# Tile 0's condition products in quarters of the array, one weight group fetched by row number from SyncE, and a block diagonal of its own for tile 2

## The chip, the cores and the metric

The kernel runs on one core of a Trainium2 chip. The core has TensorE (PE, matmuls; PEld is its weight load), VectorE (DVE), ScalarE (ACT), GpSimd (POOL) and SyncE (SP), each with its own instruction stream, and 16 DMA engines that they share. Engines meet only at semaphores. The metric is the device time of one launch in microseconds (us); less is better.

## What is computed

All arrays are float32; there are 128 conditions of 32 rows, that is 4096 rows of 256.

```python
w = cond_weights[itok]                       # (128, 32, 32), gathered by index
c = einsum('bct,bcd->bdt', x, w)             # one 32x32 matrix for each condition
x = x + linear_attention(c, W_qkv, W_out)    # phi(q), phi(k), cumulative sums over 32 rows
h = x @ W.T + lora(x, adapter index)         # (the adapted input)
x = x + sparse_ffn(h, w_gate, w_up, w_down)  # silu(gate)*up, best 2 of 4, down
```

## The kernel before

The 4096 rows are cut into 8 tiles of 512 rows (`NT`). A tile holds 16 conditions (`BPT`), in 4 groups (`GRP`) of 128 rows, so 4 conditions of 32 rows (`BPG`, `C`) share the 128 partitions of a group. Activations lie transposed: 2 halves (`h`) of 128 partitions by 512 columns. Every large product is three matmuls (`split_product`: lo, cross, hi, lines 401 to 403) on operands that ACT rounds to a "hi" part and DVE subtracts to a "lo" part.

The order on each engine is written out by hand: `head()` fills the pipeline with tiles 0, 1 and 2, then one step a tile follows, ending in `last_step()`. All synchronisation is by explicit semaphores, so an engine that waits holds everything behind it in its list.

The condition products (`cond`, L426) need, for each group, the four 32x32 matrices on the diagonal of a 128x128 operand that is zero elsewhere. There is one such buffer, `bdiag`. For tile 0:

- SP loads the row numbers (`fidx`, L325), the rows of x (`xrow`, L309) and all condition numbers (`cidx`, L327). DVE makes flat row numbers from `fidx` (`frow`, L1601).
- POOL issues four indirect gathers (L370), one a group, into `first_cond` (a view of `silu`), then one for all 128 conditions (L375) into `gathered` (a view of `y`).
- ACT and DVE each copy two of the four diagonal blocks (`first_bdiag`, L791, L1609) once all four groups have landed; ACT (`split_weight`, L759) and DVE (L1179) also split the projection weights, and DVE makes the adapter mask (L1614) ahead of that.
- PE runs `keep_warm` (30 matmuls on an idle operand, L412), then `cond(0)`; ACT (`cond_hi`, L766) and DVE (`cond_lo`, L1186) evict, and `project(0, "k0")` (L401) follows.

For tiles 1 and up the gathered weights go to DRAM (`w_sel`, L334, L335) and come back as diagonal blocks, 4 DMAs a tile (`load_bdiag`, L314), which wait for the previous tile's `cond` to have read `bdiag`. In `head()` PE runs k0, v0, q0, k1, v1 of tile 0, `cond(1)`, q1 of tile 0, k0 and q0 of tile 1, `cond(2)`, k1, q1, v0 of tile 1, `out_proj(0)`, and so on.

Of the kernel before, what the change touches and what calls it, by code (L numbers as in the profile page):

```python
# [13 lines left out]
P = 128  # L14
# [3 lines left out]
def adaln_attn_ffn(  # L18
# [28 lines left out]
    B = cond_idx.shape[0]  # L47
    C = ROWS // B
# [49 lines left out]
    with ctx:  # L98
# [3 lines left out]
        def banks(name):  # L102
            return ctx.enter_context(nc.psum_tensor(name, [P, 2, NT], F32))
# [5 lines left out]
        cidx = sb("cidx", [P, 1], I32)  # L109
# [4 lines left out]
        frow = sb("frow", [P, GRP], I32)  # L114
# [72 lines left out]

        first_cond = silu[:, 0, 0:GRP * C].rearrange("p (g d) -> p g d", g=GRP)
        phi_ahead = sb("phi_ahead", [P, KH, 2, NT])
# [8 lines left out]
        gathered = y[:].rearrange("p h n -> p (h n)")[:, 0:C * C]  # L198
# [7 lines left out]
        gate_ps, up_ps, down_ps, front_ps = (banks(f"{n}_ps") for n in ("gate", "up", "down", "front"))  # L206
        all_ps = [front_ps, gate_ps, up_ps, down_ps]

# [4 lines left out]
        def front_banks(t, *names):  # L213
# [9 lines left out]
        first_cond_in = sem("first_cond_in")  # L223
        first_bdiag_made = sem("first_bdiag_made")
        gather_in = sem("gather_in")
# [3 lines left out]
        qkv_in, wproj_in, gate_in, up_in, wd_in = (sem(f"{n}_in") for n in ("qkv", "wproj", "gate", "up", "wd"))  # L229
# [4 lines left out]
        xrow_in, xrow_ahead_in, bdiag_in, xcol_in = (sem(f"{n}_in") for n in ("xrow", "xrow_ahead", "bdiag", "xcol"))  # L234
# [31 lines left out]
            (raw_wo, wo_hi, wo_lo, wproj_in, 64),  # L266
            (raw_wa, wa_hi[:], wa_lo[:], wproj_in, 64),
            (raw_la, la_hi[:], la_lo[:], wproj_in, 64),
            (raw_lb, lb_hi[:], lb_lo[:], wproj_in, 64),
# [30 lines left out]
        def _(sp):  # L300
# [4 lines left out]

            def load_xrow(t):
# [19 lines left out]
            load_xrow(0)  # L326
            sp.dma_start(cidx[:], cond_idx).then_inc(idx_in, 16)  # L327

            sp.wait_ge(first_cond_in, 16 * GRP)
            sp.dma_start(raw_wo, w_out.rearrange("(h p) n -> p h n", p=P)).then_inc(wproj_in, 16)  # L330
            load_xrow(1)
            sp.dma_start(raw_wa, w_ada.rearrange("(h p) n -> p h n", p=P)).then_inc(wproj_in, 16)
            sp.wait_ge(gather_in, 16)
            sp.dma_start(w_sel[BPT:2 * BPT], gathered[BPT:2 * BPT]).then_inc(ahead_out, 16)  # L334
            sp.dma_start(w_sel[2 * BPT:B], gathered[2 * BPT:B]).then_inc(gather_out, 16)  # L335
            sp.dma_start(raw_la, lora_a.rearrange("(h p) n -> p h n", p=P)).then_inc(wproj_in, 16)
            sp.dma_start(raw_lb, lora_b).then_inc(wproj_in, 16)
            load_xcol(0)
            sp.wait_ge(ahead_out, 16)
            load_bdiag(1)  # L340
            load_xrow(2)
            sp.dma_start(raw_gate, w_gate.rearrange("(h p) j q -> p h j q", p=P)).then_inc(gate_in, 16)
            sp.dma_start(raw_up, w_up.rearrange("(h p) j q -> p h j q", p=P)).then_inc(up_in, 16)
            sp.wait_ge(gather_out, 16)
            load_bdiag(2)
# [20 lines left out]
        def _(pool):  # L366
            nc.gpsimd.memset(bdiag[:], 0.0).then_inc(bdiag_zero, 1)
            pool.wait_ge(first_rows_made, 1)
            for grp in range(GRP):
# [3 lines left out]
                ).then_inc(first_cond_in, 16)  # L373
            pool.wait_ge(idx_in, 16)
            nc.gpsimd.indirect_dma_start(  # L375
                out=gathered, out_offset=None, in_=cond_w,
                in_offset=bass.IndirectOffsetOnAxis(ap=cidx[:, 0:1].bitcast(U32), axis=0)).then_inc(gather_in, 16)
# [19 lines left out]
        def _(pe):  # L397
# [8 lines left out]
            def keep_warm(ps, n, emptied=None):  # L406
# [4 lines left out]
                for _ in range(n):  # L411
                    nc.tensor.matmul(ps, idle[:, 0:P], idle[:], start=True, stop=True)  # L412

            def cond(t):

                pe.wait_ge(*rows_in(t))
                if is_first(t):
                    pe.wait_ge(first_bdiag_made, BPG)
                else:
                    pe.wait_ge(bdiag_in, 16 * BPG * t)  # L420
                for h in range(KH):
                    if not is_first(t):

                        pe.wait_ge(*(freed(t - 1, f"cond{h}") if t <= NEXT else freed(t - 2, f"ada{h}")))
                    for g in range(GRP):
                        last = nc.tensor.matmul(front_bank(t, f"cond{h}")[:, P * g:P * (g + 1)],  # L426
                                                rows(t)[:, g, P * h:P * (h + 1)], bdiag[:, g, :], start=True, stop=True)
                    last.then_inc(cond_made, 1)


# [267 lines left out]
            def head():  # L698
                keep_warm(front_bank(0, "cond0"), 30)
                cond(0)  # L700
# [47 lines left out]
        def _(act):  # L748
# [12 lines left out]
            def cond_hi(t):  # L761
                for h in range(KH):
# [3 lines left out]
                    nc.scalar.copy(cond_split(t)[0][:, h], front_bank(t, f"cond{h}")).then_inc(xc_hi_made, 1)  # L766
# [18 lines left out]

            def first_bdiag():
# [968 lines left out]
```

## Time and profile before

| what | value |
|---|---|
| median of 3 runs | 431.17 us (430.44 to 432.62) |
| the profiled execution | 431.96 us, its span 429.9 us |
| PE busy | 418.3 us, 97% of the span |
| DVE busy | 393.9 us, 92% |
| ACT busy | 250.6 us, 58% |
| DMA | 22.88 MB |

The span runs from the first to the last instruction of the profiled execution. Busy time is the time in which an engine has an instruction in it; "idle before" names what ended a wait. A row that ends in "issue" had a wait for which the profile shows no engine as releaser (often a DMA).

### The profile page before, as it was taken

How to read it: one execution, taken by the hardware profiler on the slowest of the kernel's cores; microseconds unless marked ns; L12 is line 12 of the kernel's file. 1: busy time of each engine (PE TensorE's matmuls, PEld its weight loads, DVE VectorE, ACT ScalarE, POOL GpSimd, SP SyncE). 2: the span in 40 equal slices, each digit the busy share in tenths (PEclk: the TensorE clock that was granted, in tenths of full speed). 3: DMA queues.
4: the chain of work that ended last, by engine and by line, in shares of the span. 5: the costliest groups of instructions: out<-in, count | busy, mean ns of one | idle time of the engine just before them, and what ended most of it. 6: DMA issues, size and time to landing. Idle time of an engine off the chain costs nothing.

```text
span 429.9 us, 5265 instructions
## 1 busy us (share of the span) xinstructions
PE 418.3 (97%) x1910; PEld 342.9 (80%) x1910; DVE 393.9 (92%) x489; ACT 250.6 (58%) x375; POOL 15.0 (3%) x20
## 2 busy tenths in 40 slices
PE   8879999999999999999999999999999999999995
PEld 3667878888888888888888888888888888888875
DVE  1798999999999999999999998998999999978996
ACT  2667765557736695567634888267861846525441
POOL 6000000000010000100000100010000100100010
PEclk9999999999999999999999999999999999999999
DMA  4982200040003400215000340203002200200022
GB/s 140 305 307 86 69 0 0 2 132 22 1 0 51 133 19 2 31 19 153 0 2 1 53 149 0 76 24 50 0 1 99 37 12 2 38 12 0 0 26 74
DMA packets 18010, 22.88 MB, mean 53 GB/s; under 512 B 5393, under 2 KB 11089, under 8 KB 17985
## 3 DMA queue, kind: packets, MB, share of 16 engines
q1 hardware_dynamic: 15104, 17.44, 12.4%
q0 software_dynamic: 2176, 4.26, 6.6%
q10 hardware_dynamic: 704, 0.85, 0.7%
q8 instruction: 15, 0.25, 0.2%
q14 instruction: 11, 0.08, 0.1%
HBM read 14.23 MB, written 8.32 MB: 52 GB/s over the span
## 4 chain that ended last, share of the span: by engine, by line
PE 78%; DVE 5%; issue 1%; ACT 1%; DVEq 0%; ACTq 0%
PE front_ps L403 7%; PE front_ps L402 7%; PE front_ps L401 7%; PE up_ps L401 6%; PE up_ps L403 6%; PE up_ps L402 6%; PE gate_ps L401 6%; PE gate_ps L403 6%; PE gate_ps L402 6%; PE down_ps L401 6%; PE down_ps L403 6%; PE down_ps L402 6%; PE front_ps L426 2%; DVE hid L1347 1%; DVE hid L1298 1%
## 5 line engine op out<-in xcount | busy, mean ns | idle before, releaser
L831 ACT ACTIVATE silu<-gate_ps 128x512 f32<-128x512 f32 x64 | 37.7, 595 | 29.4 <-PE gate_ps L403 29.2
L401 PE MATMUL up_ps<-h_lo,up_hi 128*128 128x512 f32 x128 | 49.9, 390 | 0.6 <-DVE hid L1298 0.6
L401 PE MATMUL gate_ps<-h_lo,gate_hi 128*128 128x512 f32 x128 | 50.3, 393 | 0.0
L402 PE MATMUL gate_ps<-h_hi,gate_lo 128*128 128x512 f32 x128 | 49.8, 389 | 0.0
L403 PE MATMUL gate_ps<-h_hi,gate_hi 128*128 128x512 f32 x128 | 49.8, 389 | 0.0
L403 PE MATMUL up_ps<-h_hi,up_hi 128*128 128x512 f32 x128 | 49.8, 389 | 0.0
L402 PE MATMUL up_ps<-h_hi,up_lo 128*128 128x512 f32 x128 | 49.8, 389 | 0.0
L401 PE MATMUL down_ps<-sparse,wd_hi 128*128 128x512 f32 (+1 forms) x120 | 45.9, 382 | 0.4 <-DVE sparse L1355 0.4
L403 PE MATMUL down_ps<-sparse,wd_hi 128*128 128x512 f32 (+1 forms) x120 | 45.8, 382 | 0.0
L402 PE MATMUL down_ps<-sparse,wd_lo 128*128 128x512 f32 (+1 forms) x120 | 45.8, 382 | 0.0
L1298 DVE TENSOR_TENSOR hid<-silu,up_ps 128x512 f32<-128x512 f32 x64 | 42.8, 680 | 3.0 <-PE up_ps L403 2.4
L840 ACT ACTIVATE mag<-hid 128x512 f32<-128x512 f32 x64 | 38.7, 629 | 7.3 <-DVE hid L1298 7.1
L1347 DVE SCALAR_TENSOR_TENSOR hid<-phi_ahead,hid 128x512 f32<-128x512 bf16 (+1 forms) x68 | 40.3, 655 | 0.2
L855 ACT CAST sparse<-hid 128x1024 fp32r<-128x1024 f32 (+1 forms) x32 | 31.8, 995 | 12.8 <-DVE hid L1347 12.5
L1355 DVE TENSOR_TENSOR sparse<-hid,sparse 128x1024 fp32r<-128x1024 f32 (+1 forms) x32 | 36.6, 1155 | 2.0 <-ACT sparse L855 1.7
L401 PE MATMUL front_ps<-xc_lo,early 128*128 128x512 f32 x92 | 35.8, 389 | 0.0
L402 PE MATMUL front_ps<-xc_hi,early 128*128 128x512 f32 x92 | 35.8, 389 | 0.0
L403 PE MATMUL front_ps<-xc_hi,early 128*128 128x512 f32 x92 | 35.8, 389 | 0.0
L815 ACT CAST xc_hi<-x 128x512 fp32r<-128x512 f32 x16 | 9.5, 617 | 36.0 <-DVE x L1259 36.0
L401 PEld LDWEIGHTS up_ps<-h_lo,up_hi 128*128 128x128 f32 x128 | 24.0, 188 | 6.0 <-DVE hid L1298 1.0
L401 PEld LDWEIGHTS gate_ps<-h_lo,gate_hi 128*128 128x128 f32 x128 | 24.0, 188 | 5.2 <-DVE h_lo L1286 0.5
L402 PEld LDWEIGHTS up_ps<-h_hi,up_lo 128*128 128x128 f32 x128 | 24.0, 188 | 5.0
(188 smaller groups left out, 899.0 us busy)
## 6 DMA issues: line engine op xcount, KB each, us to landing
xcol<-in_x_cols SPq DMA_DIRECT2D x8, 512.0 KB, 5.3
xrow<-in_x_rows SPq DMA_DIRECT2D x7, 512.0 KB, 3.6
out_y<-x SPq DMA_DIRECT2D x7, 512.0 KB, 3.1
out_y<-y POOLq DMA_DIRECT2D x7, 512.0 KB, 6.2
hid<-in_w_gate SPq DMA_DIRECT2D x1, 1024.0 KB, 8.2
hid<-in_w_up SPq DMA_DIRECT2D x1, 1024.0 KB, 10.2
mag<-in_w_qkv ACTq DMA_DIRECT2D x1, 768.0 KB, 5.0
x<-in_x_rows SPq DMA_DIRECT2D x1, 512.0 KB, 5.3
```

The source lines that it names most:

```text
L401: nc.tensor.matmul(ps, w_hi, v_lo, start=start and n == 0, stop=False)
L402: nc.tensor.matmul(ps, w_lo, v_hi, start=False, stop=False)
L403: last = nc.tensor.matmul(ps, w_hi, v_hi, start=False, stop=stop and n == len(terms) - 1)
L426: last = nc.tensor.matmul(front_bank(t, f"cond{h}")[:, P * g:P * (g + 1)], rows(t)[:, g, P * h:P * (h + 1)], bdiag[:, g, :], start=True, s ...
L815: nc.scalar.copy(x1_hi[:, h], x1[:, h]).then_inc(x1_hi_made, 1)
L831: nc.scalar.activation(silu[:, b % 2], gate_ps[:, b % 2], ACT.Silu).then_inc(silu_made, 1)
L840: nc.scalar.activation(mag[:, m, j], hid[:, m, j], ACT.Abs).then_inc(mag_made, 1)
L855: nc.scalar.copy(sparse_hi[:, pair, columns(c)], hid[:, m, pair, columns(c)]).then_inc(sparse_hi_made, 1)
L1298: nc.vector.tensor_tensor(hid[:, m, j], silu[:, b % 2], up_ps[:, b % 2], ALU.mult).then_inc(hid_made, 1)
L1347: nc.vector.scalar_tensor_tensor(hid[:, m, j, cols], rank, bound, hid[:, m, j, cols], op, ALU.mult).then_inc(sparse_made, 1)
L1355: nc.vector.tensor_tensor(sparse_lo[:, pair, cols], hid[:, m, pair, cols], f32(sparse_hi[:, pair, cols]), ALU.subtract).then_inc(sparse_re ...
```

## The change

Nothing of the computed result changes; the parts are these.

- **Tile 0's products.** `first_cond_group(g)` replaces `cond(0)`: for each group, half and condition one matmul of 32 rows, 32 moving columns and 128 outputs (the `own` 32 partitions of `xrow` and `first_cond`). Condition `j` of every group writes bank `j` of a four-bank PSUM tensor: `low_ps` for half 0, `high_ps` for half 1. A group starts when its own weights are in. `first_bdiag` is gone on ACT and DVE; the evictions read the banks through a reordering view (`by_block`). `keep_warm` is 18 matmuls of 384 columns instead of 30 of 512.
- **The last group.** POOL gathers groups 0 to 2. Group 3 is fetched by SP: four times a register is loaded from `fidx` and one DMA of 4 KB is issued with it (`load_last_group`).
- **x of tile 0** is loaded in two halves.
- **Gather of the rest.** POOL's one gather of 128 conditions is now one of 16 (tile 1, into `y`) and one of 96 (into `xcol`), with separate semaphores and two index loads.
- **Tile 2's block diagonal** is `bdiag_next` (a view of `silu`), zeroed by POOL; its blocks wait only for the zeros and for `w_sel`. Tile 1's wait for the same and no longer for tile 0's `cond`; tile 3's wait for tile 1's `cond`.
- **SP's order.** x of tile 1 goes ahead of `w_out`; `w_ada` behind both stores to `w_sel`; tile 2's blocks and then `xcol` ahead of `w_gate` and `w_up`. `w_out` has its own semaphore.
- **ACT's order.** A table load (`exp_ln_set`) stands behind the `w_qkv` DMA and ahead of three small DMAs (adapter index, scale, number).

```diff
-            def first_bdiag():            (ACT; DVE has the like for its two blocks)
-                act.wait_ge(bdiag_zero, 1)
-                act.wait_ge(first_cond_in, 16 * GRP)
-                for j in range(BPG // 2, BPG):
-                    own = slice(C * j, C * (j + 1))
-                    nc.scalar.copy(bdiag[own, :, own], first_cond[own]).then_inc(first_bdiag_made, 1)
+            def first_cond_group(g):
+                if g == 0:
+                    pe.wait_ge(first_xrow_in, 16)
+                if g == GRP // 2:
+                    pe.wait_ge(*rows_in(0))
+                pe.wait_ge(first_cond_in[g], 16 * BPG if g == GRP - 1 else 16)
+                for h in range(KH):
+                    for j in range(BPG):
+                        own = slice(C * j, C * (j + 1))
+                        last = nc.tensor.matmul(first_ps[h][:, j, C * g:C * (g + 1)],
+                                                xrow[own, g, P * h:P * (h + 1)], first_cond[own, g],
+                                                start=True, stop=True)
+                    if g == GRP - 1:
+                        last.then_inc(cond_made, 1)
...
-                keep_warm(front_bank(0, "cond0"), 30)
-                cond(0)
+                keep_warm(warm_ps, 18)
+                first_cond_group(0)
+                first_cond_group(1)
+                first_cond_group(2)
+                first_cond_group(3)
...
+            def load_last_group():
+                g = GRP - 1
+                sp.wait_ge(first_idx_in, 16)
+                for j in range(BPG):
+                    own = slice(C * j, C * (j + 1))
+                    at = sp.value_load(fidx[C * j:C * j + 1, g:g + 1], min_val=0, max_val=S - 1)
+                    sp.dma_start(first_cond[own, g], cond_w[bass.ds(at, 1)].rearrange("s (c d) -> (s c) d", d=C)
+                                 ).then_inc(first_cond_in[g], 16)
...
             def load_bdiag(t):
-                sp.wait_ge(*made(t - 1, "cond1"))
+                if t > NEXT:
+                    sp.wait_ge(*made(AHEAD if t == NEXT + 1 else t - 1, "cond1"))
+                else:
+                    sp.wait_ge(bdiag_zero, t)
                 for j in range(BPG):
-                    sp.dma_start(bdiag[C * j:C * (j + 1), :, C * j:C * (j + 1)], wsel_v[t, j]).then_inc(bdiag_in, 16)
+                    own = slice(C * j, C * (j + 1))
+                    sp.dma_start(blocks(t)[own, :, own], wsel_v[t, j]).then_inc(blocks_in(t)[0], 16)
```

On PE the head changes at one place, between the warming matmuls and the first projection. The names are those of the code above. Before:

```order
L412 MATMUL front_ps<-idle 128x512 [waits idle_ready]
L412 MATMUL front_ps<-idle 128x512 x29
L426 MATMUL front_ps<-bdiag,xrow 128x128 [waits first_bdiag_made,xrow_in]
L426 MATMUL front_ps<-bdiag,xrow 128x128 x7
L401 MATMUL gate_ps<-xc_lo,early 128x512 [waits cond_freed,w_ready]
```

And PE at the same place in the change:

```order
L458 MATMUL high_ps<-idle 128x384 [waits idle_ready]
L458 MATMUL high_ps<-idle 128x384 x17
L481 MATMUL low_ps<-silu,xrow 128x32 [waits first_cond_in0,first_xrow_in]
L481 MATMUL low_ps<-silu,xrow 128x32 x3
L481 MATMUL high_ps<-silu,xrow 128x32 x4
...
L481 MATMUL low_ps<-silu,xrow 128x32 [waits first_cond_in3]
L481 MATMUL low_ps<-silu,xrow 128x32 x3
L481 MATMUL high_ps<-silu,xrow 128x32 x4
L447 MATMUL low_ps<-xc_lo,early 128x512 [waits cond_freed,w_ready]
```

Eight matmuls of 128 columns behind one wait became 32 of 32 columns behind four.

On SP, whose list also issues every bulk load of the head, the piece from the first index load to the last weights was this:

```order
L330 DMA mag<-in_w_out 128x2x256 [waits first_cond_in]
L309 DMA x<-in_x_rows 128x4x256
L332 DMA mag<-in_w_ada 128x2x256
L334 DMA w_sel<-y 16x1024 [waits gather_in]
L335 DMA w_sel<-y 96x1024
L336 DMA mag<-in_lora_a 128x2x128
L337 DMA mag<-in_lora_b 128x256
L319 DMA xcol<-in_x_cols 128x2x512
L314 DMA bdiag<-w_sel 32x4x32 [waits cond_made,ahead_out]
L314 DMA bdiag<-w_sel 32x4x32 x3
L309 DMA xrow<-in_x_rows 128x4x256 [waits cond_made]
L342 DMA hid<-in_w_gate 128x2x1024
```

In the change SP's list has the register loads, and behind them this:

```order
L335 DMA x<-in_x_rows 128x4x256 [waits first_cond_in2]
L372 DMA mag<-in_w_out 128x2x256
L374 DMA w_sel<-y 16x1024 [waits gather_ahead_in]
L376 DMA w_sel<-xcol 96x1024 [waits gather_in]
L377 DMA mag<-in_w_ada 128x2x256
L353 DMA bdiag<-w_sel 32x4x32 [waits bdiag_zero,ahead_out]
L353 DMA bdiag<-w_sel 32x4x32 x3
L380 DMA mag<-in_lora_a 128x2x128
L381 DMA mag<-in_lora_b 128x256
L335 DMA xrow<-in_x_rows 128x4x256 [waits cond_made]
L353 DMA silu<-w_sel 32x4x32 [waits bdiag_zero,gather_out]
L353 DMA silu<-w_sel 32x4x32 x3
```

Tile 1's blocks moved ahead of three loads (`lora_a`, `lora_b`, `xcol`), and tile 2's (now into `silu`) ahead of `xcol`, `w_gate` and `w_up`.

## Rows read from the trace of the kernel before

**Rows 1.** Table of stretches: length, each engine's busy time (instructions), granted clock, DMA share, GB/s

```profile
0.00:6.29 6.29, 5.10 (x13) 1.79 (x13) 0.44 (x2) 1.81 (x2) 2.96 (x8) 1.00 0.67 202
...
20.60:30.35 9.75, 6.41 (x34) 5.04 (x35) 9.27 (x13) 6.15 (x12) 0.00 (x0) 1.00 1.00 354
...
62.48:429.90 367.42, 362.64 (x1658) 301.79 (x1658) 345.36 (x427) 213.50 (x315) 8.51 (x7) 1.00 0.15 36
```

**Rows 2.** Timeline, 0 to 10 us: start, duration, engine, line, operation [idle before <-releaser]

```profile
0.74 0.40 SPq L325 DMA_DIRECT2D fidx<-in_first_idx  x1
...
3.00 0.16 DVE L1601 SCALAR_TENSOR_TENSOR frow<-fidx 128x4 int32<-128x4 int32 x1 [1.86 <-DMA fidx<-in_first_idx]
3.10 1.28 ACT L759 ACT_TABLE_LOAD   x1 [3.10 <-issue]
...
6.27 0.94 POOL L370 DMA_INDIRECT silu<-in_cond_w,frow  x1 [0.30 <-issue]
6.29 3.55 PEld L412 LDWEIGHTS front_ps<-idle 128*128 128x128 bf16 x17 [0.28 <-issue]
7.52 0.94 POOL L370 DMA_INDIRECT silu<-in_cond_w,frow  x1 [0.30 <-issue]
7.80 0.35 DVE L1614 TENSOR_SCALAR lmask<-aidx,scalars 128x128 f32<-128x128 int32 x1 [4.64 <-DMA scalars<-in_lora_id]
...
9.92 0.37 SPq L330 DMA_DIRECT2D mag<-in_w_out  x1
```

**Rows 3.** Timeline, 10 to 14 us, up to the first projection

```profile
10.63 1.83 DVE L1179 TENSOR_TENSOR early<-mag,early 128x768 fp32r<-128x768 f32 x2
10.74 2.02 PE L426 MATMUL front_ps<-bdiag,xrow 128*128 128x128 f32 x16 [0.41 <-DVE bdiag L1609]
...
11.91 0.58 ACT L766 CAST xc_hi<-front_ps 128x512 fp32r<-128x512 f32 x1 [0.46 <-PE front_ps L426]
...
13.37 0.47 PE L401 MATMUL gate_ps<-xc_lo,early 128*128 128x512 f32 x1 [0.60 <-DVE xc_lo L1186]
...
13.41 0.34 SPq L334 DMA_DIRECT2D w_sel<-y  x1
```

**Rows 4.** Weight loads of the condition products by tile: count, min/median/max ns

```profile
L426 PEld LDWEIGHTS front_ps<-bdiag,xrow x32: 186/192/192, 10.7 to 32.0; 128*128 128x128 f32 x32
```

**Rows 5.** Timeline, 16 to 26 us: SP's block loads, the second condition product

```profile
16.55 1.77 SPq L314 DMA_DIRECT2D bdiag<-w_sel  x4
...
21.78 2.02 PE L426 MATMUL front_ps<-bdiag,x 128*128 128x128 f32 x16 [1.19 <-issue]
...
24.52 1.23 DVE L1186 TENSOR_TENSOR sparse<-front_ps,sparse 128x1024 fp32r<-128x1024 f32 x1 [0.47 <-ACT sparse L766]
...
25.90 0.47 PE L401 MATMUL gate_ps<-sparse,early 128*128 128x512 f32 x1 [0.70 <-DVE sparse L1186]
```

**Rows 6.** Timeline, 30 to 43 us: the third condition product and what follows

```profile
30.14 0.39 ACT L759 CAST lb_hi<-mag 128x256 fp32r<-128x256 f32 x1
...
30.35 2.02 PE L426 MATMUL front_ps<-bdiag,xrow 128*128 128x128 f32 x16 [1.47 <-issue]
...
31.52 0.58 ACT L766 CAST sparse<-front_ps 128x512 fp32r<-128x512 f32 x1 [0.99 <-PE front_ps L426]
...
35.99 0.69 DVE L1248 TENSOR_TENSOR xc_lo<-tops,xc_hi 128x512 fp32r<-128x512 f32 x1 [0.77 <-ACT xc_hi L811]
...
37.04 1.23 DVE L1199 SCALAR_TENSOR_TENSOR phi_ahead<-mag,phi_ahead 128x1024 f32<-128x1024 f32 x1 [0.36 <-ACT phi_ahead L784]
...
42.60 0.47 PE L401 MATMUL gate_ps<-xc_lo,la_hi 128*128 128x512 f32 x1 [0.68 <-DVE xc_lo L1265]
```

**Rows 7.** DMA issues of 10 to 30 us: count, KB each, median us to landing

```profile
w_sel<-y SPq DMA_DIRECT2D x1, 384.0 KB, 4.5
...
bdiag<-w_sel SPq DMA_DIRECT2D x8, 16.0 KB, 3.4
w_sel<-y SPq DMA_DIRECT2D x1, 64.0 KB, 3.1
```

More of the change, by code:

```diff
@@ L47, in adaln_attn_ffn @@
     B = cond_idx.shape[0]
+    S = cond_w.shape[0]
     C = ROWS // B
@@ L188, in adaln_attn_ffn, with blocks, blocks_in @@
         first_cond = silu[:, 0, 0:GRP * C].rearrange("p (g d) -> p g d", g=GRP)
+        bdiag_next = silu[:, 1].rearrange("p (g d) -> p g d", g=GRP)
+        def blocks(t):
+            return bdiag_next if t == NEXT else bdiag
+        def blocks_in(t):
+            return (bdiag_next_in, 16 * BPG) if t == NEXT else (bdiag_in, 16 * BPG * (t if t == AHEAD else t - 1))
         phi_ahead = sb("phi_ahead", [P, KH, 2, NT])
@@ L204, in adaln_attn_ffn, with first_blocks_ps, by_block @@
         w_sel = nc.dram_tensor("w_sel", (B, C * C), F32).ap()
-        gate_ps, up_ps, down_ps, front_ps = (banks(f"{n}_ps") for n in ("gate", "up", "down", "front"))
+        low_ps, high_ps = banks("low_ps"), banks("high_ps")
+        front_ps, gate_ps = low_ps[:, 0:2], low_ps[:, 2:4]
+        up_ps, down_ps = high_ps[:, 0:2], high_ps[:, 2:4]
         all_ps = [front_ps, gate_ps, up_ps, down_ps]
+        first_ps = [low_ps, high_ps]
+        warm_ps = high_ps[:, BPG - 1, GRP * C:]
+        def first_blocks_ps(h):
+            return first_ps[h][:, :, 0:GRP * C].rearrange("p b (g d) -> p b g d", g=GRP)
+        def by_block(v, h):
+            return v[:, h].rearrange("p (g b d) -> p b g d", g=GRP, b=BPG)
         def front_bank(t, name):
@@ L222, in adaln_attn_ffn @@
         first_rows_made = sem("first_rows_made")
-        first_cond_in = sem("first_cond_in")
-        first_bdiag_made = sem("first_bdiag_made")
-        gather_in = sem("gather_in")
+        first_xrow_in = sem("first_xrow_in")
+        first_cond_in = [sem(f"first_cond_in{g}") for g in range(GRP)]
+        gather_ahead_in, gather_in = sem("gather_ahead_in"), sem("gather_in")
         gather_out, ahead_out = sem("gather_out"), sem("ahead_out")
@@ L228, in adaln_attn_ffn @@
         tables_in = sem("tables_in")
-        qkv_in, wproj_in, gate_in, up_in, wd_in = (sem(f"{n}_in") for n in ("qkv", "wproj", "gate", "up", "wd"))
+        qkv_in, wo_in, wproj_in, gate_in, up_in, wd_in = (
+            sem(f"{n}_in") for n in ("qkv", "wo", "wproj", "gate", "up", "wd"))
         w_hi_ready = sem("w_hi_ready")
@@ L233, in adaln_attn_ffn @@
         mask_ready = sem("mask_ready")
-        xrow_in, xrow_ahead_in, bdiag_in, xcol_in = (sem(f"{n}_in") for n in ("xrow", "xrow_ahead", "bdiag", "xcol"))
+        xrow_in, xrow_ahead_in, bdiag_in, bdiag_next_in, xcol_in = (
+            sem(f"{n}_in") for n in ("xrow", "xrow_ahead", "bdiag", "bdiag_next", "xcol"))
         cond_made, phi_in_made, v_made, out_made, xa_made, ada_made = (
@@ L367, in _ @@
             nc.gpsimd.memset(bdiag[:], 0.0).then_inc(bdiag_zero, 1)
+            nc.gpsimd.memset(bdiag_next, 0.0).then_inc(bdiag_zero, 1)
             pool.wait_ge(first_rows_made, 1)
-            for grp in range(GRP):
+            for grp in range(GRP - 1):
                 nc.gpsimd.indirect_dma_start(
```

90 lines of the change are left out of this document (48 added, 42 removed).

## The prediction

> **What bounds the kernel now.** I read the table of stretches first. From 62.48 us to the end PE is busy 362.64 of 367.42 us [rows 1]: behind the head nothing but PE's own work is left, and every start there waits for something of the same stream, so a head that is shorter by d moves the whole rest by d. The change touches only the head. There the timeline tells where PE stands still. The first projection starts at 13.37 us [rows 3]; from there PE waits 1.19 us ahead of the second condition product, 0.70 us ahead of tile 1's k0 [rows 5], 1.47 us ahead of the third condition product and 0.68 us at 42.60 [rows 6]. The two waits "issue" have no engine behind them; those matmuls wait for `bdiag` and x, so for DMAs, in a stretch where the DMA share is 1.00. In that stretch DVE is busy 9.27 of 9.75 us [rows 1]: shortening only PE's waits would soon meet DVE. So I follow both.
>
> **The start of tile 0.** Before: the fourth gather's instruction ended at 8.46 (7.52 + 0.94), and SP, which waited for all four groups, issued at 9.92 [rows 2]: a gather lands 1.46 us behind its instruction. The third ended at 7.21, so groups 0 to 2 are in at 8.67. DVE and ACT copy no blocks. DVE's mask (7.80, 0.35) and the two splits of 1.83 us [rows 2, 3] would end at 9.98 without the copies. ACT's table load of 1.28 us (it stood at 3.10 [rows 2]) now sits ahead of the small DMAs that the mask waits for; if their landing moves by all of it, the splits end at 11.3, otherwise at 9.98.
>
> Group 3 is new. A DMA of a few KB took 2.26 us from issue to use (0.74 to 3.00 [rows 2]); SP issues one of a block in 0.44 us (four in 1.77 [rows 5]). SP is free for it at about 3.1 (two halves of x and two index lists in front, 0.45 each). The register load has no row. Its bounds: nothing (group 3 in at 3.1 + 3 x 0.44 + 2.26 = 6.7), or as long as that smallest DMA round trip, 2.26 us (3.1 + 4 x 2.26 + 3 x 0.44 + 2.26 = 15.7). A load from SBUF into SP's own register is nearer to an instruction than to a DMA; I take 0.6 us, as long as an issue and a bit: 3.1 + 2.4 + 1.3 + 2.3 = 9.1.
>
> The Trainium skill has a price on either side: "DMA: Bandwidth & Descriptors" (latency and other measured facts) gives a register load a floor of about 600 ns, by which group 3 would be in at 9.1 as well; "Runtime: NRT & Kernel Launch" shows the launch's own register load at about 1.3 us, by which it would be in at 11.9 and the sum 2.3 us later. No row here shows one.
>
> The 32 small matmuls are new too. A float32 matmul shows as two records; 16 records of 128 columns took 2.02 us with a last record of some 0.3, so 0.116 us each [rows 3]. With 32 columns the columns alone would need a quarter, 0.029; if the weights (128 columns as before) set the pace, up to 0.116. I take 0.06 in between. Warming ends about when it did: up to 6.29 PE took 5.10 us for 13 records of 512 columns, 0.42 each, the pace of 1.2 GHz, from there 0.21 each (3.55 for 17), that of 2.4 [rows 1, 2]. 16 records of 384 columns at 0.32 fill the same 5.1 us, so PE is free at 6.6. Groups 0 and 1 then lie beside the gathers; group 2 starts at 8.67 and takes 16 x 0.06 = 0.96, group 3 starts at 9.6, its half 0 ends at 10.1. Group 3's landing at 9.1 is hidden behind group 2, until the register load costs over 0.7 us.
>
> Here the Trainium skill speaks for the change: "TensorE: Matmul & The Clock Gate", section on packing small matmuls, says that weight loads overlap running matmuls only where row groups differ, as they do from quarter to quarter. By it the price is nearer 0.03 than 0.116, and the first projection 0.7 us earlier than I put it. No row here has operands in quarters.
>
> From half 0 to the first projection it was 13.37 - 11.91 = 1.46 us [rows 3] (ACT's eviction, DVE's, PE's start); the reordering views move the same 512 columns, so I keep it. First projection: 10.1 + 0.05 + 1.46 = **11.6, 1.8 us earlier**. DVE's splits (9.98 to 11.3) end ahead of its eviction or cost 0.6 of this.
>
> **The DMAs behind it.** PE would reach the second condition product at 21.78 - 1.19 - 1.8 = 18.8 [rows 5]. The gather of 16 is issued when the index lists are in, near 8, and lands about 10.5; x of tile 1 and `w_out` go out meanwhile. Its store took 3.1 us [rows 7]; with SP's wait for the larger gather (13.4 before, with 512 KB instead of 448 [rows 3]) the blocks go out at about 13.8, the last at 15.1, and land 3.4 later [rows 7], at 18.5 to 19. So the wait of 1.19 goes, though the product is not what decides next. DVE comes out of tile 0's work at 24.05 and then waits 0.47 for ACT before tile 1's lo part at 24.52 [rows 5]; this is all its idle time from 20.60 to 30.35 [rows 1]. That work moves with tile 0, by 1.8; the wait of 0.47 goes if the product starts by 19.6. Tile 1's k0: 25.90 - 1.8 - 0.47 = **23.6, 2.3 us earlier**.
>
> Tile 2's blocks went out only behind the second product and behind 2 MB of weights, and PE waited 1.47 for them [rows 6]. Now they wait for the large store, out near 13.4 and 4.5 us on its way [rows 7], so they are issued by 19.5 and land by 23; PE needs them at 23.6 + 3.0 = 26.6. The wait goes, the third product starts 3.7 earlier, but again the others are not ready: ACT had waited 0.99 us for it (lb_hi ends at 30.53, eviction at 31.52), and DVE's only gaps up to 37.04 were 0.77 and 0.36 [rows 6]. ACT can thus come to 2.3 + 0.99 = 3.3 earlier and DVE to 2.3 + 1.13 = 3.4. PE at 42.60 waits for DVE [rows 6], so the head gains **3.3 us**. `w_gate`, `w_up` and `xcol` now leave behind tile 2's blocks, some 1 to 2 us later; I cost that at nothing, since their first users (ACT's split between the two parts of tile 0's attention, DVE's add at about 40) come behind all waits named here. Were `w_gate` the last to come, each us would cost one.
>
> Sum against the profiled execution: 431.96 - 3.3 = 428.7. The median shown is 0.8 us below that execution, so the predicted median is 431.17 - 3.3 = **427.9**. The bounds of the small matmuls and of the register load move it nearly one to one. Quarter price 0.029: 427.2 (DMAs then begin to hold). If tile 1's blocks land after 19.6, each us costs one.
>
> **Rivals.**
> *The first projection is no earlier.* A register load midway between its bounds, 1.1 us, puts group 3 at 11.1 and the projection at 13.1, 0.3 earlier; small matmuls at 0.116 run from 6.6 without pause, 56 of them end at 13.1, projection at 14.6, 1.2 later. The DVE and ACT gaps (0.47 + 0.99) still go: 431.2 - 0.3 or + 1.2, - 1.5, gives 429.4 to 430.9, no change. For it: neither price has a row.
> *The weight loads of small matmuls do not overlap.* One load lasts 0.192 us [rows 4]. If 56 run one behind the other, half 0 ends at 17.4, the projection starts at 18.9, 5.5 later, and the time is 435.2: slower. It decides from 0.16 us a record (projection 3.7 later). A register load at its upper bound does the same: group 3 at 15.7, projection 4.3 later, 434.0. Against it: the same loads passed at 0.116 each before.
> *The clock falls.* Between 6.6 and 11.6 PE has only 64 short records. If it drops to the lower level, 1.2 GHz, until it has worked as long as at the start (5.1 us at half pace [rows 1, 2]), it loses 2.6 us in the projections that DVE's work hangs on: 430.5; with the small matmuls at double price too, 431.5. Against it: the 16 records behind waits of 1.19 and 1.47 us took 2.02 us [rows 5, 6], as the first 16 did [rows 3]. The Trainium skill's page on TensorE's clock gate has idleness bring the lower level back, which is what would do this here.
> *The DMA order gives nothing.* If a full DMA queue delays the blocks as much as before, only the 1.8 us of tile 0 remains: 429.4, still just faster.
>
> **The numbers.** A difference of 0.5% (2.2 us) is what can be told from none: faster means under 429.0. Forecast, with its own range 426.8 to 429.0: 0.58. First projection no earlier: 0.19. Clock: 0.09. Loads one behind the other, or a register load near its upper bound: 0.09. DMA order without effect: 0.05, half of it on either side of 429.0. That makes faster 0.61, same 0.28, slower 0.11. The range takes in all but the slowest case and the lowest corner: 426.5 to 431.8.
>
> **What would show it.** Right: the first projection near 11.6, group 3's matmuls right behind group 2's, no wait of over 0.3 us ahead of the two later condition products, tile 1's k0 at about 23.6, everything behind 40 us there shifted by some 3.3. Wrong: PE waiting for `first_cond_in3`; records of L481 spaced over 0.1 us; projection matmuls at 0.45 instead of 0.23 us; DVE's mask later than 9; or a new wait near 30 to 40 us for `w_gate` or `xcol`.

## The result, and the profile after

The change measures 430.11 us (median of 20 runs, 428.85 to 431.73) against 431.51 for the kernel before (20 runs): the ratio is 0.9967, 95% interval 0.9955 to 0.9979. That is 1.4 us less, not the 3.3 us forecast, and inside the 0.5% that the prediction called no change. The profiled execution took 430.15 us with a span of 428.4 us, 1.5 less than the span before.

The page of the profile shows the main thing in one line, the granted clock in 40 slices of 10.7 us (tenths):

```profile
PEclk9699999999999999999999999999999999999999
```

Before, no slice was under 9; now the second is at 6. The table of stretches places it, PE alone (length, busy and instructions, granted clock, DMA share, GB/s):

```profile
6.50:8.50 2.00, 0.63 (x3) 1.00 0.41 81
8.50:9.50 1.00, 0.95 (x36) 1.00 0.03 4
...
10.25:10.50 0.25, 0.25 (x12) 0.80 0.71 45
10.50:10.75 0.25, 0.04 (x3) 0.50 0.52 49
...
12.00:16.50 4.50, 4.50 (x11) 0.50 0.75 208
...
17.20:17.50 0.30, 0.30 (x3) 0.96 1.01 232
```

PE stood still or did little between 6.5 and 8.5 us, then worked through the small matmuls; near 10.4 the clock fell to 0.50, which is the 1.2 GHz level, and it came back at 17.2. The timeline of the same stretch, all engines:

```profile
1.21 5.93 PE L458 MATMUL high_ps<-idle 128*128 128x384 bf16 x18 [1.21 <-DVE idle L1655]
...
4.11 3.79 SPq L343 DMA_DIRECT2D silu<-in_cond_w  x4
...
7.98 0.34 DVE L1666 TENSOR_SCALAR lmask<-aidx,scalars 128x128 f32<-128x128 int32 x1 [5.24 <-DMA scalars<-in_lora_id]
...
8.55 0.42 PE L481 MATMUL low_ps<-silu,xrow 32*128 32x32 f32 x8 [1.42 <-DMA silu<-in_cond_w,frow]
...
9.28 0.40 SPq L335 DMA_DIRECT2D x<-in_x_rows  x1
...
10.37 0.59 ACT L826 CAST xc_hi<-low_ps 128x512 fp32r<-128x512 f32 x1 [3.02 <-PE low_ps L481]
...
11.82 0.76 PE L447 MATMUL low_ps<-xc_lo,early 128*128 128x512 f32 x1 [1.28 <-DVE xc_lo L1242]
12.39 0.63 PE L448 MATMUL low_ps<-xc_hi,early 128*128 128x512 f32 x1
12.81 0.63 PE L449 MATMUL low_ps<-xc_hi,early 128*128 128x512 f32 x1
...
13.71 0.33 SPq L374 DMA_DIRECT2D w_sel<-y  x1
```

The first projection starts at 11.82, 1.55 us earlier than before [rows 3]. But its matmuls follow each other every 0.43 us; the usual step is 0.23. Further on:

```profile
17.14 1.74 SPq L353 DMA_DIRECT2D bdiag<-w_sel  x4
...
21.29 1.95 PE L467 MATMUL low_ps<-bdiag,x 128*128 128x128 f32 x16
...
26.14 0.47 PE L447 MATMUL low_ps<-sparse,early 128*128 128x512 f32 x1 [1.53 <-DVE sparse L1245]
...
28.98 1.95 PE L467 MATMUL low_ps<-silu,xrow 128*128 128x128 f32 x16
...
41.31 0.47 PE L447 MATMUL low_ps<-xc_lo,la_hi 128*128 128x512 f32 x1 [0.28 <-DVE xc_lo L1324]
```

The second condition product has no wait in front of it, and starts only 0.5 us earlier. Tile 1's k0 starts at 26.14, **later** than the 25.90 before [rows 5]. The third product starts at 28.98 instead of 30.35, without a wait [rows 6], and from there the lead stays: 1.29 us at 41.31, 1.5 at the end of the span. So of the two gains that the forecast added up, the one of tile 0 was gone by 26 us, and what was measured came from the wait for tile 2's blocks.

### The profile page after: what moved, and what is told of

Same layout as the page of the kernel before. It is cut to its first block, busy times and chain, and to the rows that moved or that the text cites. A ratio compares the mean times of both kernels' runs of the same rounds, so it can differ in the third digit from the quotient of the medians.

```text
span 428.4 us, 5361 instructions
## 1 busy us (share of the span) xinstructions
PE 417.3 (97%) x1946; PEld 344.0 (80%) x1946; DVE 392.4 (92%) x487; ACT 249.6 (58%) x373; POOL 15.9 (4%) x21
## 4 chain that ended last, share of the span: by engine, by line
PE 79%; DVE 5%; issue 1%; ACT 0%; DVEq 0%
PE low_ps L447 14%; PE low_ps L448 14%; PE low_ps L449 14%; PE high_ps L447 12%; PE high_ps L448 12%; PE high_ps L449 12%; PE low_ps L467 2%; DVE hid L1406 1%; DVE hid L1357 1%; DVE early L1414 1%; DVE phi_ahead L1378 1%; DVE inner L1374 1%; DVE sparse L1414 0%; DVE phi_ahead L1385 0%; DVE phi_ahead L1397 0%
## 5 line engine op out<-in xcount | busy, mean ns | idle before, releaser
L447 PE MATMUL high_ps<-h_lo,up_hi 128*128 128x512 f32 x128 | 49.9, 390 | 0.6 <-DVE hid L1357 0.6
L447 PE MATMUL low_ps<-h_lo,gate_hi 128*128 128x512 f32 x128 | 50.3, 393 | 0.0
L449 PE MATMUL low_ps<-h_hi,gate_hi 128*128 128x512 f32 x128 | 49.8, 389 | 0.0
L448 PE MATMUL low_ps<-h_hi,gate_lo 128*128 128x512 f32 x128 | 49.8, 389 | 0.0
L449 PE MATMUL high_ps<-h_hi,up_hi 128*128 128x512 f32 x128 | 49.8, 389 | 0.0
L448 PE MATMUL high_ps<-h_hi,up_lo 128*128 128x512 f32 x128 | 49.8, 389 | 0.0
L447 PE MATMUL high_ps<-sparse,wd_hi 128*128 128x512 f32 (+1 forms) x120 | 45.9, 383 | 0.3 <-DVE sparse L1414 0.3
L448 PE MATMUL high_ps<-sparse,wd_lo 128*128 128x512 f32 (+1 forms) x120 | 45.8, 382 | 0.0
L449 PE MATMUL high_ps<-sparse,wd_hi 128*128 128x512 f32 (+1 forms) x120 | 45.8, 382 | 0.0
L1357 DVE TENSOR_TENSOR hid<-silu,high_ps 128x512 f32<-128x512 f32 x64 | 42.7, 678 | 3.3 <-PE high_ps L449 2.7
L448 PE MATMUL low_ps<-xc_hi,early 128*128 128x512 f32 x96 | 38.3, 399 | 0.0
L449 PE MATMUL low_ps<-xc_hi,early 128*128 128x512 f32 x96 | 38.3, 399 | 0.0
```

Source lines behind the costliest of these rows:

```text
L447: nc.tensor.matmul(ps, w_hi, v_lo, start=start and n == 0, stop=False)
L448: nc.tensor.matmul(ps, w_lo, v_hi, start=False, stop=False)
L449: last = nc.tensor.matmul(ps, w_hi, v_hi, start=False, stop=stop and n == len(terms) - 1)
L1357: nc.vector.tensor_tensor(hid[:, m, j], silu[:, b % 2], up_ps[:, b % 2], ALU.mult).then_inc(hid_made, 1)
```

## The experiments

Theory: the fall of the clock took the rest. Rivals: the DMAs decide in any case; the fall belongs to the small matmuls and can't be moved; SyncE's loads by row number cost something.

### First group: the clock and tile 2's blocks

The change again, as it is:

> The change itself again, so that the variants run beside it on one chip. About 1.4 us under the kernel before (429.5 to 430.5). The granted clock is expected at 0.5 from about 10.4 to 17.2 us of the span once more; if the clock theory is right this stretch is what the forecast of 3.3 us lost.

429.70 us, ratio 0.9952 (0.9934 to 0.9971). Its profile shows the clock at a mean of 0.66 from 12 to 20 us and k0 at 26.21.

**More warming:** 27 matmuls instead of 18.

```diff
-                keep_warm(warm_ps, 18)
+                keep_warm(warm_ps, 27)
```

> The change with 27 instead of 18 warming matmuls, so that PE works up to about 8.6 us, when the weights of the first groups land, instead of standing still from 7.14 to 8.55. Clock theory: the granted clock stays at 1.00, the first projection stays at about 11.8, the twelve projection matmuls at 0.43 us go at 0.23, and PE is 2.4 us earlier at the second condition product; tile 1's blocks, issued up to 18.9, then make it wait until about 20.9, and tile 1's k0 starts at about 24.9 instead of 26.1: 1.2 us (1 to 2) less than the change. Rival, DMAs alone decide: the blocks land as before, the wait only moves, 0 to 0.3 us less. Rival, it is the sparse small matmuls and not the standstill ahead of them that let the clock fall: the clock falls all the same, no difference.

429.14 us, 0.9948 (0.9929 to 0.9966); the profiled span was 427.0. PE by stretch:

```profile
8.00:12.00 4.00, 2.57 (x67) 0.99 0.46 155
12.00:20.00 8.00, 8.00 (x29) 0.79 0.70 196
```

The clock fell all the same, but later and for a shorter time, and k0 started at 24.79 instead of 26.14. Of the medians only 0.56 us shows, within what two of them can be told apart by. The expectation that it stays at 1.00 failed for this profile; over its whole span it was 1.00 in two of the six executions (table in the fifth group).

**The kernel before with the change's warming**, nothing else:

```diff
-                keep_warm(front_bank(0, "cond0"), 30)
+                keep_warm(front_bank(0, "cond0")[:, GRP * C:], 18)
...
-                    nc.tensor.matmul(ps, idle[:, 0:P], idle[:], start=True, stop=True)
+                    nc.tensor.matmul(ps, idle[:, 0:P], idle[:, GRP * C:], start=True, stop=True)
```

> The kernel before with the change's warming (18 matmuls of 384 columns instead of 30 of 512), nothing else. PE stands still from 7.1 to 10.7 us. Clock theory: the granted clock falls there and the first projections run at half pace for some us: 1.5 to 3 us more than the kernel before (433 to 434.5). Rival: the shorter warming costs nothing, since PE waits anyway: no difference.

432.20 us, ratio 1.0019 (1.0007 to 1.0031): 0.8 us more, less than expected. Its timeline:

```profile
11.46 3.62 PE L426 MATMUL front_ps<-bdiag,xrow 128*128 128x128 f32 x16 [5.53 <-DVE bdiag L1609]
...
16.47 0.50 PE L401 MATMUL gate_ps<-xc_lo,early 128*128 128x512 f32 x1 [0.54 <-DVE xc_lo L1186]
...
30.57 2.02 PE L426 MATMUL front_ps<-bdiag,xrow 128*128 128x128 f32 x16
```

PE stood still for 5.53 us, the granted clock was 0.50 from 8 to 14, and tile 0's products took 3.62 us instead of 2.02; the first projection is 3.1 us late (0.7 of it came from the blocks, in later here). But the third condition product starts at 30.57, only 0.22 behind the kernel before. There it had waited 1.47 for its blocks [rows 6]. A clock that falls in the head cost the old kernel only 0.8 us, since tile 2's blocks came last anyway; the new one has no such wait behind which it could hide.

**More warming, with tile 2's blocks back in the one buffer** and behind the gate and up weights:

```diff
-            return bdiag_next if t == NEXT else bdiag
+            return bdiag
...
-                if t > NEXT:
-                    sp.wait_ge(*made(AHEAD if t == NEXT + 1 else t - 1, "cond1"))
+                if t > AHEAD:
+                    sp.wait_ge(*made(t - 1, "cond1"))
...
             sp.wait_ge(gather_out, 16)
-            load_bdiag(2)
             load_xcol(0)
             sp.dma_start(raw_gate, w_gate.rearrange("(h p) j q -> p h j q", p=P)).then_inc(gate_in, 16)
             sp.dma_start(raw_up, w_up.rearrange("(h p) j q -> p h j q", p=P)).then_inc(up_in, 16)
+            load_bdiag(2)
```

> As the run with more warming, but tile 2's blocks go into the one buffer again, wait for the second condition product and stand behind the gate and up weights in SyncE's order. If tile 2's own buffer is worth what the forecast said, PE waits about 1.5 us at the third condition product and about 1 us comes back at the end (0.7 to 1.5 more than the run with more warming). If other waits hide it, no difference.

434.74 us, 1.0071 (1.0052 to 1.0089): 5.6 more than with the own buffer, far over the expected 0.7 to 1.5.

```profile
33.24 3.75 PE L467 MATMUL low_ps<-bdiag,xrow 128*128 128x128 f32 x16 [5.18 <-issue]
```

PE waits 5.18 us, and behind the wait the clock is down again (3.75 us for 16 records that take 2.02). In this run `w_gate` leaves at 20.90, 2 us later than in the kernel before (18.84), and the blocks behind it are issued at 22.48. The run undoes two things at once, the buffer and the place in SyncE's order, and its 5.6 us hold the cost of the low clock behind the wait too. So it shows that the early blocks of tile 2 carry the whole gain and more, not how much is the buffer's alone.

### Second group: the data behind the clock

**More warming again:**

> The change with 27 warming matmuls again, beside the variants of this group. As in its first run.

429.20 us, 0.9957 (0.9940 to 0.9974), k0 at 24.76.

**Early blocks.** Index list first; x of tile 1 and `w_out` behind the small store:

```diff
+            sp.dma_start(cidx[0:BPT, 0:1], cond_idx[BPT:2 * BPT]).then_inc(idx_ahead_in, 16)
             load_first_xrow()
...
-            load_xrow(1)
-            sp.dma_start(raw_wo, w_out.rearrange("(h p) n -> p h n", p=P)).then_inc(wo_in, 16)
             sp.wait_ge(gather_ahead_in, 16)
             sp.dma_start(w_sel[BPT:2 * BPT], gathered).then_inc(ahead_out, 16)
+            load_xrow(1)
+            sp.dma_start(raw_wo, w_out.rearrange("(h p) n -> p h n", p=P)).then_inc(wo_in, 16)
+            sp.wait_ge(ahead_out, 16)
+            load_bdiag(1)
             sp.wait_ge(gather_in, 16)
             sp.dma_start(w_sel[2 * BPT:B], gathered_rest).then_inc(gather_out, 16)
```

> More warming, and tile 1's weights earlier: the index list of the gather of 16 goes out ahead of x, x of tile 1 and w_out stand behind that gather's store, and tile 1's blocks go out without a wait for the gather of 96. If landing of tile 1's blocks is what holds PE at the second condition product, the wait there goes (blocks issued by about 14 instead of 17.1) and 0.5 to 1.5 us less than with more warming alone. If DVE's chain through tile 0 decides, at most 0.3 us less.

427.76 us, 0.9918 (0.9896 to 0.9940), the lowest median of all, 3.5 us under the kernel before; its interval touches that of more warming alone (0.9957) only at the edge. In its profiled execution (428.72 us, clock 0.79 from 12 to 20) the blocks were issued at 13.46 instead of 17.14 and PE had nothing to wait for at the second product. That execution had slow projections too, but most of the others did not: the mean clock over the span was 1.00 in four of the other five, and the spans of those four were 425.4 to 425.9 us against its 426.9.

**Half by half:** all 16 small matmuls of half 0, then those of half 1, behind one wait.

```diff
-                first_cond_group(0)
-                first_cond_group(1)
-                first_cond_group(2)
-                first_cond_group(3)
+                first_cond_all()
```

> More warming, and the small matmuls of half 0 of all groups ahead of those of half 1, behind one wait for all groups. The evictions of half 0 can start 0.8 us earlier (9.5 instead of 10.4), the first projection at about 11.0. If the first projection sets the end one to one, 0.4 to 0.8 us less than with more warming; if the blocks' landing decides, 0 to 0.2.

429.03 us, 0.9943 (0.9923 to 0.9963): no gain. PE's wait names the new DMA:

```profile
9.27 1.09 PE L481 MATMUL low_ps<-silu,xrow 32*128 32x32 f32 x32 [1.82 <-DMA silu<-in_cond_w]
10.15 1.10 PE L481 MATMUL high_ps<-silu,xrow 32*128 32x32 f32 x32
```

SyncE's group 3 lands at about 9.2, the forecast's 9.1; group by group that is hidden, half by half it is not. It also gives the price of the small matmuls at the high clock: 32 records in about 0.88 us, 0.028 each.

**GpSimd gathers group 3** (27 warming matmuls):

```diff
-            for grp in range(GRP - 1):
+            for grp in range(GRP):
...
-            load_last_group()
```

> More warming, but GpSimd gathers group 3 too, as before the change, and SyncE issues no loads by row number. Its gather of 16 moves back by the 1.3 us of one gather only if the index list is in by then (it was not: GpSimd waited 1.65 us for it), so 0 to 0.5 us more if the gathers land together; if group 3 lands 1.3 us behind the others, as the forecast took it, the first projection is 1 us later and 0.5 to 1 us comes back.

428.85 us, 0.9942 (0.9922 to 0.9961), span 426.6. In this profile the clock stayed up:

```profile
8.00:12.00 4.00, 2.63 (x68) 1.00 0.62 192
12.00:20.00 8.00, 6.92 (x30) 1.00 0.71 178
```

and the timeline is the one that the forecast had drawn, but for one wait:

```profile
11.83 0.47 PE L446 MATMUL low_ps<-xc_lo,early 128*128 128x512 f32 x1 [1.30 <-DVE xc_lo L1241]
...
20.18 2.02 PE L466 MATMUL low_ps<-bdiag,x 128*128 128x128 f32 x16 [1.26 <-issue]
24.30 0.47 PE L446 MATMUL low_ps<-sparse,early 128*128 128x512 f32 x1 [0.70 <-DVE sparse L1244]
...
39.56 0.47 PE L446 MATMUL low_ps<-xc_lo,la_hi 128*128 128x512 f32 x1 [0.26 <-DVE xc_lo L1323]
```

The last row is 3.04 us ahead of the kernel before [rows 6], the span 3.3. The first projection is where it was in the change (11.82). What differs between them is the clock; here PE then waits 1.26 us for tile 1's blocks.

### Third group: can the clock be held?

**32 warming matmuls** instead of 18:

> The change with 32 warming matmuls, which end at about 8.5 us or when the first groups land. With 27 they ended at 7.4 to 7.8 and the clock still fell at about 11.5. If what counts is how much PE does ahead of the small matmuls, the clock stays at 1.00 or falls later than 12, tile 1's k0 starts at about 24.3 and the time is 428.5 to 429.0, under the run with 27. If it is the wait of 1.3 us behind the small matmuls, it falls as with 27 and the time is 429.1.

429.70 us, 0.9961 (0.9945 to 0.9977), no better than the change. The clock was not held, in the profile or in any of the 12 executions:

```profile
1.20 7.05 PE L458 MATMUL high_ps<-idle 128*128 128x384 bf16 x32 [1.20 <-DVE idle L1655]
8.27 0.42 PE L481 MATMUL low_ps<-silu,xrow 32*128 32x32 f32 x8
```

```profile
12.00:20.00 8.00, 8.00 (x30) 0.82 0.73 196
```

The small matmuls follow the warming without a standstill, and the clock fell all the same, at 11.5. So the standstill ahead of the small matmuls is not needed for it.

**Work behind group 3:** 27 warming matmuls, and four more before half 1's signal.

```diff
                     if g == GRP - 1:
+                        for _ in range(4 * h):
+                            last = nc.tensor.matmul(warm_ps, idle[:, 0:P], idle[:, GRP * C:], start=True, stop=True)
                         last.then_inc(cond_made, 1)
```

> The change with 27 warming matmuls and four more between the last small matmul and its signal: PE works 0.6 us longer in the wait for the first projection, and the evictions of half 1 start up to 0.2 us later. If the wait there lets the clock fall, it stays up or falls later: 428.5 to 429.0 and tile 1's k0 at about 24.4. If not, 429.1 to 429.4.

428.93 us, 0.9940 (0.9917 to 0.9964), clock 0.81 and k0 at 25.15. Not held in the profile; over the whole span it was 1.00 in three of the six executions.

**GpSimd's group 3 and early blocks:**

> 27 warming matmuls, group 3 gathered by GpSimd, and the early order for tile 1's blocks. In the run with GpSimd's gather the clock stayed at 1.00 and PE waited 1.26 us for tile 1's blocks at 20.18. Without that wait VectorE's chain through tile 0 decides, whose wait for ScalarE was 0.54: 0.3 to 0.6 us less than that run (428.3 to 428.6), or 427.8 if the medians follow the earlier run with early blocks.

429.11 us, 0.9937 (0.9914 to 0.9961), clock 0.79: the median misses both figures of the expectation. Its ten times run from 427.48 to 430.67, and the clock sorts them: the two with a mean of 1.00 took 427.48 and 427.51, the seven at 0.996 428.93 to 429.38, the one at 0.992 430.67.

**All parts,** with 30 warming matmuls and four behind:

> As the one with GpSimd's group 3 and early blocks, with 30 warming matmuls and four more behind the small ones. If its clock already held in most runs, no difference or 0.2 us more for the later evictions; if it fell in some, the median comes down to about 427.5.

428.76 us, 0.9934 (0.9913 to 0.9956), clock 1.00; the hoped-for 427.5 did not come. k0 started at 23.92, the earliest of all profiles. Then a limit came up that the forecast had named:

```profile
31.66 1.05 ACT L820 CAST gate_hi<-hid 128x1024 fp32r<-128x1024 f32 x1 [0.75 <-DMA hid<-in_w_gate]
```

ScalarE waits for `w_gate`, and PE at the adapter product for 1.05 us (39.88).

### Fourth group: source or work

**GpSimd's group 3 with the change's 18 warming matmuls:**

> The change with group 3 gathered by GpSimd and the change's own 18 warming matmuls. If the source of group 3 held the clock, it holds here too: tile 1's k0 at about 24.3, 428.9 us. If TensorE's work ahead of the first projection held it, it falls at 9 to 11 us, k0 is at about 26 and the time is 429.7 to 430.1, as for the change.

430.45 us, 0.9976 (0.9960 to 0.9991), k0 at 25.61:

```profile
8.00:12.00 4.00, 3.28 (x64) 0.57 0.67 184
12.00:20.00 8.00, 7.53 (x27) 0.79 0.71 179
```

The clock fell here, and in none of the 12 executions was its mean 1.00. So the source of group 3 doesn't hold the clock. Against the same kernel with 27 warming matmuls (0.9942) it is 0.3% slower, the intervals just touching: between 18 and 27 the warming counts, in the medians too.

**Work on both sides,** 31 warming matmuls and four behind, group 3 by SyncE:

> The change with 31 warming matmuls and four more behind the small ones, group 3 by SyncE as in the change. If TensorE's work decides, the clock stays at 1.00 or falls for less than 2 us, PE waits for tile 1's blocks at 20 us and the time is 428.6 to 428.9. If it was the source of group 3, the clock falls at about 11.5 to 12.5 and the time is 429.0 to 429.7.

429.46 us, 0.9942 (0.9920 to 0.9964):

```profile
11.96 0.47 PE L447 MATMUL low_ps<-xc_lo,early 128*128 128x512 f32 x1 [0.53 <-DVE xc_lo L1244]
```

```profile
12.00:20.00 8.00, 8.00 (x28) 0.79 0.75 223
```

The clock fell at about 12.3, and the time is the one of the second expectation, though the run before had ruled its cause out; over the whole span the clock was 1.00 in four of the six executions, with spans of 426.6 to 427.7, no shorter than those of 27 warming matmuls. In the profile PE had no standstill ahead of the small matmuls and one of 0.53 us behind them, and lost the clock all the same.

**All parts, `w_gate` ahead of `xcol`:**

```diff
-            load_xcol(0)
             sp.dma_start(raw_gate, w_gate.rearrange("(h p) j q -> p h j q", p=P)).then_inc(gate_in, 16)
+            load_xcol(0)
```

> All parts (group 3 by GpSimd, early blocks, 30 warming matmuls and four more behind), and w_gate issued ahead of xcol. ScalarE's wait of 0.75 us for w_gate goes, and with it the 1.05 us of TensorE ahead of tile 0's adapter product: 0.5 to 0.8 us less than the run with all parts (428.76), 428.0 to 428.3. If xcol becomes the late one (first used at 37 us), no difference.

428.99 us, 0.9928 (0.9907 to 0.9950). ScalarE's wait for `w_gate` is gone, but the clock was at 0.81 in this profile, so PE came later anyway; inconclusive.

### Fifth group: one kernel, several executions

The last run and the one with all parts are the same code up to 21 us, one with the clock up, one down. So the kernel with GpSimd's group 3 and 27 warming matmuls was profiled three more times.

> The kernel with 27 warming matmuls and group 3 by GpSimd once more, one look. Clock theory: tile 1's k0 starts at about 24.3 us if the granted clock stays at 1.00 from 12 to 20 us, and later by 0.5 to 2 us if its mean there is 0.66 to 0.9. If k0 stays at 24.3 whatever the clock, the theory falls.

> The same kernel, a second look, with the same expectation: k0 at 24.3 us with the clock up, later with it down.

> The same kernel, a third look, with the same expectation: k0 at 24.3 us with the clock up, later with it down.

| execution | first projection | mean clock, 12 to 20 us | tile 1's k0 | adapter product | span |
|---|---|---|---|---|---|
| GpSimd group 3, first | 11.83 | 1.00 | 24.30 | 39.56 | 426.6 |
| second | 11.78 | 0.79 | 25.17 | 40.35 | 427.4 |
| third | 11.80 | 0.65 | 26.30 | 41.47 | 428.5 |
| fourth | 12.03 | 0.82 | 25.14 | 40.32 | 427.4 |
| the change | 11.82 | 0.67 | 26.14 | 41.31 | 428.4 |

The rows of the third execution, PE by stretch and then its k0:

```profile
12.00:20.00 8.00, 8.00 (x24) 0.65 0.75 190
```

```profile
26.30 0.47 PE L446 MATMUL low_ps<-sparse,early 128*128 128x512 f32 x1 [1.53 <-DVE sparse L1244]
```

One kernel, nothing changed: the first projection stays within 0.25 us, and everything behind it moves with the clock, up to 2.0 us at k0 and 1.9 in the span. With the clock down this kernel is where the change is; with it up, its span is 3.3 us under the kernel before, as forecast, though k0 is 0.7 us behind the forecast's 23.6.

Every timed execution also has its span and the mean granted clock of the whole span. Sorted by it (spans in us, number of executions in brackets, 0.999 counted as 1.00):

| kernel | 1.00 | 0.996 | 0.992 | 0.988 |
|---|---|---|---|---|
| the change (26) | none | 427.1 to 427.3 (5) | 427.9 to 428.5 (17) | 429.4 to 429.9 (4) |
| 27 warming matmuls (15) | 426.8 to 427.5 (4) | 427.0 to 427.4 (7) | 428.5 to 428.9 (4) | none |
| 27 warming matmuls, GpSimd group 3 (9) | 426.4 to 426.9 (4) | 427.0 to 427.4 (4) | 428.5 (1) | none |
| 27 warming matmuls, early blocks (16) | 425.4 to 425.9 (6) | 426.9 to 427.5 (9) | 428.8 (1) | none |

The kernel before was at 1.00 in 63 of 70 such executions (427.9 to 430.6 us); in the other seven (0.995 or 0.996) it took 430.5 to 432.5. The last row of the table joins early blocks with group 3 by SyncE and by GpSimd. It shows what the profiles alone don't: with the clock up early blocks are worth 1.4 us (SyncE's group 3, both on one chip) or 0.9 (GpSimd's, on two chips), and at 0.996 nothing, since the profiles with the clock down have no wait for tile 1's blocks. With the clock up and the blocks early the span is about 3.5 us under the kernel before on the same chip (medians 425.75 against 429.2 and 425.65 against 429.15); with the clock up alone it is 2.6 (426.55 against 429.2). The 3.3 us that the profiles show for the same case flatter it, since the profiled execution of the kernel before (429.9) was itself 0.7 above that median.

Two rivals fall: the DMAs don't decide once the clock is down (PE waits for them only with the clock up, 1.26 us), and more warming moves the fall, or avoids it in some executions. For the third, SyncE's loads by row number, the table leaves room for a few tenths at 1.00 (426.8 to 427.5 against 426.4 to 426.9) and for nothing at 0.996.

## Why the prediction was wrong

The step that failed is "PE would reach the second condition product at 21.78 - 1.19 - 1.8 = 18.8", and with it "That work moves with tile 0, by 1.8" for VectorE. The start of it held: the first projection came at 11.82 (forecast 11.6). The step took the projections behind it at full clock; they followed each other every 0.43 us instead of 0.23, PE reached the product at 21.29, and tile 1's k0 started at 26.14 instead of 23.6. The same kernel with the clock up and down (24.30 and 26.30) gives the clock 2.0 us of this.

The forecast had this as a rival, "The clock falls", with its place and a loss of 2.6 us, which gave 430.5; measured were 430.1. Its chance was put at 0.09, on the argument that waits of 1.19 and 1.47 us elsewhere had left no slow matmuls. Those waits each stood alone in full work. Here three things came together: PE still between the warming and the data (1.42 us in this profile, 2.62 in another), 64 records of 0.028 us, and 1.28 us more of waiting. The old kernel's warming reached to 10.3 us, across all of this; the diff cut it by more than half (30 x 512 columns to 18 x 384), and the prediction read it only as what gets the clock up, not as what keeps it up. With its warming cut the old kernel lost the clock too, in all 12 executions.

Which of the three does it is not shown. The clock fell without the first (32 warming matmuls), and with the first gone and the last cut to 0.53 us (work on both sides). What those two runs still share with the change is the stretch of small matmuls; no run took that away while keeping the rest. The stretch can't be the only way to lose it either: seven of 70 executions of the kernel before were below 1.00 too.

A second step was wrong as well, hidden by the first: tile 1's blocks, which the forecast issued at 13.8, went out at 17.14. The table above puts the two together: with the clock up and the blocks early the head gains about 3.5 us, near the 3.3 forecast; with the clock up alone 2.6.

The other steps:

- **Small matmuls.** Taken at 0.06 us a record, in truth 0.028, the lower bound (columns alone), while one of their weight loads lasts 0.187 us. The Trainium skill, "TensorE: Matmul & The Clock Gate", Part 3 on packing small matmuls, has weight loads overlap running matmuls only where row groups differ, as they do here. By that rule, the trace agrees.
- **Gathers.** A landing 1.46 us behind the instruction was read off the last gather, when the DMA engines had emptied. Beside the bulk loads they took longer: the first group was in by 8.55, 4.3 us behind its instruction's end (4.23), and the third, read off SyncE's next issue (9.28) as in the forecast, at 9.28 instead of 8.67, 2.5 us behind its own (6.80). It cost nothing, as PE came to that group at 9.43.
- **Group 3.** In at 9.1 forecast; about 9.2 in the run half by half, the only one in which PE waited for it. The loads by row number take 3.79 us for four, issue included. ACT's table load did not delay the mask (7.98).
- **Tile 1's blocks.** The gather of 16 was put at 10.5; SyncE issued the store behind it at 13.71. It shared the engines with 768 KB of x and `w_out` issued meanwhile; that this is what delayed it was not tested by itself. With the clock up this costs a wait of 1.26 us at the second product and puts k0 at 24.3 instead of 23.6. With the clock down it is hidden.
- **Tile 2's blocks.** The wait of 1.47 us is gone. In the change this is worth the 1.3 us that remain; with the blocks late again (one buffer, behind the weights) 5.6 us came back, part of it a clock that fell again.
- **The weights behind.** `w_gate` left at 22.83, 4 us later than before (18.84), not 1 to 2. Costing that at nothing held in the change. In the run with all parts, where it left at 23.86 and k0 started at 23.92, it did not: ScalarE waited 0.75 us for it and PE 1.05 at the adapter product.
- **The rest moves as a block.** It did: 1.29 us at 41 us, 1.5 at the end of the span.
- **The chances.** From the cases' own chances the same class adds up to 0.305 and slower to 0.09, not 0.28 and 0.11; and 429.4, called "still just faster", lies above the limit of 429.0.

What stays open: what PE has to do between 5 and 12 us for the clock to hold in every execution. No variant did it for certain. The mean clock was 1.00 in none of 38 executions with 18 warming matmuls, in 17 of 46 with 27, in none of 12 with 32, and in 13 of 24 with four more behind the small ones. Work between the small matmuls and the first projection beyond four matmuls was not tried. The kernel before spread over 2.7 us at a mean clock of 1.00; that spread is not explained either.

## What to carry to other kernels

Matmuls that only keep PE busy may be doing two jobs, getting the clock up and keeping it up until the data is there; cutting them because the work behind them got shorter can cost more than that work saved. Making them reach further helped here only in part (27), or not at all (32). Price a shorter head at both levels of the clock, and look at the granted clock of the new stretch before any other cause. A wait that hides behind another is not worth its length: here the whole 1.3 us came from the wait that stood last (tile 2's blocks), and 1.55 us at the first projection came to nothing. And compare times at equal clock where every execution has its own: the early blocks are worth about 1 us with the clock up and nothing with it down, and a median mixes the two.

## What was not expected of the hardware

- The clock's rise and fall differ between executions of one kernel. The change's 18 warming matmuls took 5.93 us in one execution and 4.38 in another, from the same start:

```profile
1.21 4.38 PE L458 MATMUL high_ps<-idle 128*128 128x384 bf16 x18 [1.21 <-DVE idle L1655]
```

  and in four executions of one kernel the mean clock from 12 to 20 us was 1.00, 0.79, 0.65 and 0.82. The Trainium skill, "TensorE: Matmul & The Clock Gate", Part 1, says that the same kernel shows different numbers of slow matmuls from run to run. By that, the trace agrees. One profile can't tell what the clock costs a kernel.
- 32 matmuls of 32 rows and 32 columns in float32 (64 records) take 1.8 us, less than 8 of 128 by 128 (2.02).
- A row number read into a SyncE register with its DMA takes about 1.15 us each (first issue at 4.1, fourth at 7.6, in the change).
